# Twin rows in the last node block, edge-score products moved, deeper broadcasts

## The edit

- The left factor's last block is one matrix: rows 0 to 52 hold the high part of the last 53 nodes and rows 64 to 116 the low part; the adjacency rows stand twice. Rows 53 to 60 of each half hold the edge weights, against scores in rows 53 to 60. So the last block has one part to multiply, and what writes its rows makes two copies of 64.
- The edge-weight product goes into the bank of the last pair of node products, and is rounded with it.
- The scores are rounded in a small buffer, and five small transfers put them, and the twin rows, into the adjacency block ahead of its store.
- The score products run on VectorE in two halves; ScalarE lays out the attributes for them.
- The source numbers are broadcast into five buffers instead of two.
- The first ring has the order of the second (four nodes innermost).

```diff
             def block(g, b, part, hs=(0, 1), last_block=False):
-                for a in range(2):
+                for a in range(2 if b < NB - 1 else 1):
...
+        def copies_of(b, first=0):
+            at = (b - first) * P
+            if b < NB - 1:
+                return [(slice(0, P), slice(at, at + P))]
+            return [(slice(0, 64), slice(at, at + 64)), (slice(64, P), slice(at, at + 64))]
...
             def y_pair(l, p):
+                    for to, at in copies_of(b):
+                        for k in range(k0, 2):
+                            for a, w in ((0, 0), (0, 1), (1, 0)):
+                                last = T.matmul(y_bank(l, p)[to, i * F:(i + 1) * F], hT[:, a, k, at], whl[l % 2][:, w, 2 + k, :],
+                                                start=(k == 0 and a == 0 and w == 0), stop=(k == 1 and a == 1 and b < NB - 1))
+                if p == NP2 - 1:
+                    pe.wait_ge(ew_set, l + 1)
+                    pe.wait_ge(w_in, 16 * (1 if l == 0 else 2 * l + 2))
+                    for k in range(2):
+                        last = T.matmul(y_bank(l, p)[:, 0:F], ewl[:, k, :], wraw[:, k, :], start=False, stop=(k == 1))
...
+            def place_es(q, place):
+                sp.wait_ge(es_hi, q + 1)
+                sp.wait_ge(es_lo, q + 1)
+                last_rows = slot(place)[:, NB - 1, :]
+                for base in (0, 64):
+                    sp.dma_start(last_rows[base + ES_HI:base + ES_HI + 4, :], esh[0:4, :]).then_inc(es_placed, 16)
+                    sp.dma_start(last_rows[base + ES_LO:base + ES_LO + 4, :], esh[32:36, :]).then_inc(es_placed, 16)
+                sp.dma_start(last_rows[64:64 + TAIL, :], last_rows[0:TAIL, :]).then_inc(es_placed, 16)
...
                 def broadcast_low(j):
+                    if j >= BCAST:
+                        sp.wait_ge(sel_ready, 2 * (j - BCAST + 1))
                     if j >= 2:
-                        sp.wait_ge(sel_ready, 2 * (j - 1))
-                    sp.dma_start(slo_bc[j % 2], flat(slo_row, j * P * PIECE, [[0, P], [1, P * PIECE]])).then_inc(sel_in, 16)
-                    if j + 1 < PIECES:
-                        sp.wait_ge(sel_in, 16 * (j + 1))
+                        sp.wait_ge(sel_in[j % 2], 16 * (j // 2))
+                    sp.dma_start(slo_bc[j % BCAST], flat(slo_row, j * P * PIECE, [[0, P], [1, P * PIECE]])).then_inc(sel_in[j % 2], 16)
...
-                    G.tensor_tensor(prod[0:PA, :, :, :], md[0:PA, :, :].unsqueeze(1).broadcast_to((PA, 4, WD, P)), v,
-                                    ALU.mult).then_inc(prod_ready, 1)
...
                 def es_sum(q):
-                    dve.wait_ge(prod_ready, q + 1)
-                    V.tensor_reduce(esw[q][0:PA, :].rearrange("p (k r) -> p k r", r=WD), prod[0:PA, :, :, :], AX.X,
-                                    ALU.add).then_inc(esw_ready, 1)
+                    dve.wait_ge(awk_ready, q + 1)
+                    dve.wait_ge(md_ready, q + 1)
+                    for i in range(2):
+                        V.tensor_tensor(prod[0:PA, :, :, :], md[0:PA, :, :].unsqueeze(1).broadcast_to((PA, 2, WD, P)),
+                                        awk[0:PA, 2 * i:2 * i + 2, :].unsqueeze(2).broadcast_to((PA, 2, WD, P)), ALU.mult).then_inc(prod_ready, 1)
+                        dve.wait_ge(prod_ready, 2 * q + i + 1)
+                        last = V.tensor_reduce(esw[q][0:PA, 8 * i:8 * i + 8].rearrange("p (k r) -> p k r", r=WD), prod[0:PA, :, :, :],
+                                               AX.X, ALU.add)
...
-                    V.tensor_tensor(ring1[m % 2], iot_rep, slom[:, w0:w0 + BATCH].unsqueeze(1).broadcast_to((P, P, BATCH)), ALU.is_equal)
+                    for to, vals, n in ((ring1[m % 2], slom, P), (ring2[m % 2], key2, HC)):
+                        last = V.tensor_tensor(to, iot_rep[:, 0:n, 0:4].unsqueeze(1).broadcast_to((P, 4, n, 4)),
+                                               vals[:, w0:w0 + BATCH].rearrange("p (i u) -> p i u", u=4).unsqueeze(2).broadcast_to((P, 4, n, 4)),
+                                               ALU.is_equal)
...
-                            last = T.matmul(win_bank(n)[:, u * HC:(u + 1) * HC], ring1[m % 2][:, :, 4 * i + u],
+                            last = T.matmul(win_bank(n)[:, u * HC:(u + 1) * HC], ring1[m % 2][:, i, :, u],
```

More of the change, by code:

```diff
@@ L18 @@
 LASTW = N - (CH - 1) * CW
+ES_HI = TAIL
+ES_LO = TAIL + 4
+PLACES = 5
 GB = 5
@@ L40 @@
 HALF = 16
+BCAST = 5
 GBLK = 6
@@ L145, in build @@
         sent = cut(adj32, 16320, 368)
-        slo_bc = [cut(adj32, 16800 + 2048 * i, 2048, f16) for i in range(2)]
+        slo_bc = [cut(adj32, at, 2048, f16) for at in (16800, 18848, 14752, 12704, 10656)]
         oh_hi = [cut(adj32, 20896 + 400 * i, 400, f16).rearrange("p (e b) -> p e b", b=NB) for i in range(2)]
@@ L159, in build @@
         sel = [cut(adj32, 26432 + 400 * i, HALF * NB).rearrange("p (e b) -> p e b", b=NB) for i in range(2)]
-        prod = cut(adj32, 26432, 16 * P).rearrange("p (k r e) -> p k r e", r=WD, e=P)
+        prod = cut(adj32, 26432, 8 * P).rearrange("p (k r e) -> p k r e", r=WD, e=P)
+        awk = cut(adj32, 27456, 4 * P).rearrange("p (k e) -> p k e", e=P)
         esw = [cut(adj32, 28480 + 16 * i, 16) for i in range(CH)]
-        ring1 = [cut(adj32, 28672 + 1024 * i, 1024, f16).rearrange("p (c s) -> p c s", s=BATCH) for i in range(2)]
+        ring1 = [cut(adj32, 28672 + 1024 * i, 1024, f16).rearrange("p (i c u) -> p i c u", c=P, u=4) for i in range(2)]
         iot_rep = cut(adj32, 30720, 1024, f16).rearrange("p (c s) -> p c s", s=BATCH)
@@ L207, in build @@
         ident_h = sb("ident_h", [P, P], f16)
+        ident_2 = sb("ident_2", [P, 64], f16)
+        low_row = sb("low_row", [P, 1], i32)
+        real_row = sb("real_row", [P, 1], f32)
+        ew_row = sb("ew_row", [P, 1], f32)
         dtab = sb("dtab", [P, 2, NB], f16)
@@ L391, in _ @@
                 window_dinv(1)
[L392 to L397, removed]
-                    G.tensor_tensor(prod[0:PA, :, :, :], md[0:PA, :, :].unsqueeze(1).broadcast_to((PA, 4, WD, P)), v,
-                                    ALU.mult).then_inc(prod_ready, 1)
[L400 to L403, removed]
+                for q in range(2, CH):
+                    pool.wait_ge(md_ready, q - 1)
+                    window_dinv(q)
+                    pool.wait_ge(awk_ready, q - 1)
+                    window_att(q)
             def eyes(f):
@@ L418, in eyes @@
                     v = slot(g)[:, b, a:a + w]
-                    last = nc.gpsimd.tensor_tensor(v, v, ident_h[:, p0:p0 + w], ALU.add)
+                    last = nc.gpsimd.tensor_tensor(v, v, ident_h[:, p0:p0 + w] if b < NB - 1 else ident_2[:, :], ALU.add)
                 last.then_inc(eye_added, 1)
@@ L431, in _ @@
                         for k, b in enumerate(bs):
-                            r = rows_of(b)
-                            last = nc.gpsimd.tensor_tensor(xrow[0:r, b, :], xrow[0:r, b, :], vtmp[u % 4][0:r, k, :], ALU.add)
+                            last = nc.gpsimd.tensor_tensor(xrow[:, b, :], xrow[:, b, :], vtmp[u % 4][:, k, :], ALU.add)
                         last.then_inc(vsum_done, 1)
@@ L552, in _ @@
                     load_es(c, es_in)
-                    sp.wait_ge(es_hi, c + 1)
-                    sp.wait_ge(es_lo, c + 1)
+                    sp.wait_ge(gen_loaded, (c + 1) * len(gen_blocks))
+                    place_es(c, 0)
+                    sp.wait_ge(es_placed, 16 * PLACES * (c + 1))
+                    if c == CH - 1:
+                        store_twins(0)
                     sp.dma_start(adj_dram[:, c * CW:(c + 1) * CW].rearrange("(b p) n -> p b n", p=P), slot(0)).then_inc(gen_stored, 16)
@@ L585, in _ @@
                                  att.unsqueeze(1).broadcast_to((P, n, 4 * EC))).then_inc(att_parts, 16)
-                load_w(1, 0, 0)
+                sp.wait_ge(key_stored, 48)
                 for j in range(2, PIECES):
                     broadcast_low(j)
-                sp.wait_ge(att_parts, 32)
+                    if j == BCAST:
+                        load_w(1, 0, 0)
+                        sp.wait_ge(att_parts, 32)
+                for j in (PIECES - 2, PIECES - 1):
+                    sp.wait_ge(sel_in[j % 2], 16 * (j // 2 + 1))
                 load_bc(dinv)
@@ L607, in es_in_slot, with place @@
                     load_es(q, es_in)
+                def place(q):
+                    sp.wait_ge(win_kept, (q + 1) * KEEPS)
+                    place_es(q, q)
                 def keep(q):
-                    sp.wait_ge(es_hi, q + 1)
-                    sp.wait_ge(es_lo, q + 1)
+                    sp.wait_ge(es_placed, 16 * PLACES * (q + 1))
                     store_adj(q, adj_stored[q % SLOTS])
[L614 to L624, removed]
-                    if q == CH - 1:
[L626 to L636, removed]
+                    if q == CH - 1:
+                        store_twins(q)
                     if q >= SLOTS:
@@ L640, in _ @@
```

(143 more changed lines are left out.)

164 lines of the change are left out of this document (68 added, 96 removed).

## The program it belongs to

```python
# L0, five times:
edge_fea = concatenate([edge_attr[:, 3:] @ ew1[l], edge_attr[:, 0:3] @ ew2[l]], -1)
msg = norm[:, None] * (h[row] + edge_fea)          # norm = dinv[row] * dinv[col]
agg = segment_sum(msg, col)
h = relu(concatenate([h, agg], 1) @ mlp_w[l] + mlp_b[l]);  h = batch_norm(h)
# then
x = layernorm(x + L0(x)); x = layernorm(x + L1(x)); x = layernorm(x + L2(x)); x = layernorm(x + L3(x))
# L1: mean of h[col] over row;  L2: two normalized convolutions with self loops;  L3: sum of h[col] over row
```

## Baseline

| what | us |
|---|---|
| median of three runs | 1748.19 (1741.96 to 1748.4) |
| the profiled execution's own time | 1745.01 |
| its span | 1743.2 |
| TensorE busy (matmul) | 1609.3 (92%) |
| VectorE busy | 855.3 (49%) |
| ScalarE busy | 412.8 (24%) |
| GpSimd busy | 118.0 (7%) |
| TensorE busy, of the stretch 0 to 150 us | 94.74 |
| TensorE busy, of 150 to 300 us | 122.98 |
| TensorE busy, of 1260 to 1743 us | 470.13 |

### Its profile

The page is one execution under the profiler, slowest core; times in us unless marked ns, Lnnn a source line. Parts: engine busy times, 40 slices in busy tenths (PEclk is TensorE's granted clock), DMA queues, the critical chain, the costliest instruction groups (busy, mean ns, idle before and its releaser), DMA issues.

```text
span 1743.2 us, 23618 instructions
## 1 busy us (share of the span) xinstructions
PE 1609.3 (92%) x10003; PEld 951.6 (55%) x10003; DVE 855.3 (49%) x1666; ACT 412.8 (24%) x874; POOL 118.0 (7%) x116
## 2 busy tenths in 40 slices
PE   4767887998999999989999999789999999999997
PEld 3666554765555555555555555445555555555553
DVE  7876889556677862163116211653432223434332
ACT  2500333444210420041004100642221111222111
POOL 1000445000000000000000000000001111000000
PEclk8855988999999999999999999999999999999999
DMA  7544043436144216433442446736444444466600
GB/s 173 224 155 189 16 146 112 162 133 211 46 155 143 66 63 236 143 100 100 148 142 85 145 127 141 159 73 145 143 135 141 143 142 137 126 134 137 156 28 23
DMA packets 351335, 225.98 MB, mean 130 GB/s; under 512 B 174898, under 2 KB 347597, under 8 KB 349430
## 3 DMA queue, kind: packets, MB, share of 16 engines
q1 hardware_dynamic: 350214, 221.98, 42.1%
q0 software_dynamic: 1008, 2.41, 0.5%
HBM read 150.08 MB, written 34.16 MB: 106 GB/s over the span
## 4 chain that ended last, share of the span: by engine, by line
PE 82%; DVE 10%; ACT 3%; DMA 2%; issue 2%; POOL 0%; DVEq 0%; ACTq 0%; SPq 0%
PE ps L1566 65%; PE ps L1583 5%; PE ps L1550 4%; PE ps L1861 4%; PE ps L1713 4%; PE ps L1726 2%; DMA adj<-slo_row 2%; DVE adj L1220 1%; DVE adj L1221 1%; ACT adj L875 1%; DVE adj L1004 1%; ACT adj L885 1%; DVE dop L997 1%; DVE adj L1059 1%; DVE work L945 0%
## 5 line engine op out<-in xcount | busy, mean ns | idle before, releaser
L1566 PE MATMUL ps<-adj,work 128*128 128x448 f16 x4900 | 978.4, 355 | 7.0 <-DVE work L945 4.2
L1566 PEld LDWEIGHTS ps<-adj,work 128*128 128x128 f16 x4900 | 481.7, 99 | 428.3 <-issue 12.1
L1566 PE MATMUL ps<-adj 128*128 128x448 f16 x1400 | 267.5, 353 | 0.0
L1566 PEld LDWEIGHTS ps<-adj 128*128 128x128 f16 x1400 | 136.8, 98 | 126.0 <-issue 0.4
L1004 DVE TENSOR_TENSOR adj<-ps,adj 128x448 f32<-128x448 f32 x70 | 43.4, 620 | 322.5 <-PE ps L1566 322.4
L730 ACT ACTIVATE adj<-adj,fcol 128x448 f32<-128x448 f32 x70 | 46.3, 667 | 492.0 <-DVE adj L1007 491.9
L945 DVE SCALAR_TENSOR_TENSOR work<-ps,work 128x448 f16<-128x448 f32 (+3 forms) x75 | 43.1, 613 | 243.7 <-ACT work L920 240.6
L795 ACT ACTIVATE adj<-ps 128x400 f16<-128x400 f32 x196 | 93.1, 501 | 212.8 <-PE ps L1713 212.8
L1713 PE MATMUL ps<-adj 128*128 128x100 f16 x784 | 99.5, 274 | 23.0 <-DVE adj L1221 14.5
L1713 PEld LDWEIGHTS ps<-adj 128*128 128x128 f16 x784 | 85.3, 148 | 49.4 <-DVE adj L1221 17.9
L1550 PE MATMUL ps<-adj,work 128*128 128x256 f16 (+1 forms) x702 | 91.9, 283 | 16.6 <-DVE work L990 16.4
(11 more groups left out here) (164 smaller groups left out, 1062.8 us busy)
## 6 DMA issues: line engine op xcount, KB each, us to landing
adj<-adj_dram SPq DMA_DIRECT2D x42, 2800.0 KB, 10.4
adj_dram<-adj SPq DMA_DIRECT2D x7, 2800.0 KB, 10.9
adj<-slo_row SPq DMA_DIRECT2D x13, 1024.0 KB, 4.6
att_table<-adj SPq DMA_DIRECT2D x2, 3328.0 KB, 14.5
adj<-in_x SPq DMA_DIRECT2D x8, 640.0 KB, 8.9
adj<-in_L_gnn_mlp_w SPq DMA_DIRECT2D x10, 256.0 KB, 8.3
key_table<-adj SPq DMA_DIRECT2D x1, 1664.0 KB
dnv_table<-adj SPq DMA_DIRECT2D x1, 1664.0 KB
```

Of the source, the lines that this page charges most:

```text
L1566: last = T.matmul(acc[g % 2][h], part[:, a, b, h * P:(h + 1) * P], slot(g)[:, b, :], start=(b == 0 and a == 0), stop=ends)
```

## Timing with the edit

The edit saved 1.0% of the run time.

The change takes the kernel from 1747.29 to 1727.82 us (medians of four runs each), a ratio of 0.9895 with a 95% interval of 0.9878 to 0.9911: 19.5 us faster, where 45 were forecast. The profiled execution's span went from 1743.2 to 1725.2 us.

What follows compares the result with a forecast made beforehand. The prediction took the kernel as bound by the score lookup chain, layer 0's VectorE stalls beside GpSimd, and TensorE in 63 sparse products; 16, 13 and 16 us, together 45, off 1748.2 gave 1703 us, range 1680 to 1722.

Steps and rivals of the forecast that it cites:

- The lookup: Score lookup: five buffers take the broadcast off the path, VectorE's 4.7 us per piece then ends last; about 16 us saved.
- The sparse products: 63 TensorE-bound sparse products: two fewer matmuls each save 23.8 us, less doubled rows and moved edge-weight product; 16 us remain.
- the forecast's 0.66 us: Doubled rows in the sparse products: six small matmuls nine times, priced at 1.97 us for 18, 6 us together.
- Layer 0: Layer 0's windows: moving score products to VectorE removes about 33 us of stalls, adds 17 us; counted gain 13 us.
- The way to slower that the forecast named: Placing transfers queue behind the previous column group's store: six groups wait 14 us each, ending about 1787 us; slower chance 0.03.
- copies of edge rows: Layer 0 windows: added copies of edge rows give a little of the gain back, no separate size stated.

## Review

### Why the forecast came out wrong

The forecast was 45 us from three terms; 19.5 us came. Two terms held and one had the wrong sign.

**The lookup: right.** The forecast said that five buffers take the broadcast off the path, that VectorE's 4.7 us of work per piece then ends last, and that 16 us go. A piece takes 4.6 us after the change, and the first ring behind the lookup starts 14.4 us earlier, although the lookup began about 2 us later (its first one-hot stands on the chain of waits at 89.06 us, against 86.82). With two buffers put back alone that ring starts at 166.74 us, against 165.59 before the change, and the kernel takes 1744.8 us: the buffers alone carry this gain.

**The sparse products: right in the sum.** The forecast was 23.8 us from two products fewer, 0.38 us, in each of 63 groups, less 8 us for doubled rows and the moved edge-weight product: 16 us. From the dense product of layer 0's last group on, where 57 groups get shorter (21.7 us by 0.38), 14.0 us came. In the last four aggregations the copies of the last rows cost less than the forecast's 0.66 us (six more row products take 0.36 us, 2.62 to 2.98). But in the inner layers the copies and the edge-weight product (it stood between the layers before) together make the gap at the last pair 3.59 us instead of 2.28, which is 5.2 us in four layers.

**Layer 0: the step that failed.** The forecast set the stalls of VectorE beside GpSimd, 33 us, against the score products' 17 us on VectorE, and counted 13 us of gain. Both sizes on VectorE were right. Before the change six rings beside a GpSimd product took 5.2 to 6.4 us and a rounding of the scores 5.7, and without the stalls the same work between 145 and 302 us takes 34.2 us less. The products take two times 1.22 us, 2.4 for the estimated 2.5. The sum failed where it took a difference of two busy times on VectorE for a gain of the kernel: it put at nothing the new wait of VectorE for ScalarE's layout of the attributes. ScalarE lays them out behind windows that TensorE has still to make, VectorE waits for that layout in its fixed order and makes no ring, and TensorE then runs out of rings. This is the main cause of the missing gain: VectorE waits 17.4 us for the layout, TensorE's waits for rings grow from 14.5 to 25.2 us, and the stretch from the first ring behind the lookup to the dense product of layer 0's last group grew from 228.5 to 238.9 us. The granted clock fell with it, from 0.93 to 0.90 in the mean of that stretch.

Two runs show it. With six of the seven layouts placed one to three batches of windows earlier, and the same work, VectorE's wait is gone, TensorE's waits for rings fall to 11.1 us, the stretch takes 221.2 us at a clock of 0.94, and the kernel takes 1711.2. With the product put back on GpSimd, stalls and all, and no layout, the stretch takes 229.2 us and the kernel 1718.3. So, with the rest of the change the same, the move of the product cost 9.7 us of that stretch as it was ordered, and gave 8.0 once its input came in time.

Even those 8.0 us hardly came from the rings: TensorE waits 11.9 us for rings with the product on GpSimd and 11.1 with the earlier layouts, while its wait for a placement is 9.8 against 5.9 and its wait for ScalarE 6.3 against 4.5. In layer 0 the forecast had 15 us, 13 from the stalls and some 2 from fewer products, where 10.4 were lost, so 25.4 are missing: the earlier layouts bring back 17.7, and 7.7 stay missing.

The Trainium skill states, in SBUF — State Buffer, section "SBUF: two separate sides", that VectorE and GpSimd share a pair of ports as an exclusive lock, which a VectorE instruction with two inputs in SBUF contends for against a GpSimd instruction that reads SBUF, and which the one that starts first keeps to its end. By that rule a ring, which has two such inputs, waits out the GpSimd product. The trace of the kernel before agrees: a second ring that started about 1 us behind a GpSimd product of 6.58 us took 6.38 us and ended about 0.9 us after it, and the next one took 0.98 us (start us, length us):

```profile
217.61 6.58 POOL L398 TENSOR_TENSOR adj<-adj 112x2048 f32<-112x2048 f32 x1 [11.82 <-DVE adj L1250]
218.66 6.38 DVE L1221 TENSOR_TENSOR adj<-adj 128x1600 f16<-128x1600 f16 x1
...
227.35 0.98 DVE L1221 TENSOR_TENSOR adj<-adj 128x1600 f16<-128x1600 f16 x1
```

**The way to slower that the forecast named** was the placing transfers (which put the scores and the twin rows into the last block) behind the previous group's store, 14 us in six groups. It did not come so: TensorE waits once for a placement, 6.0 us before the last block of the first group, and without any placing the kernel takes 1721.0 us. That is a second, smaller part of the missing gain. The forecast took something off for the copies of edge rows, but gave it no size.

What stays open: with the layouts earlier, TensorE still waits 11.1 us for rings, 5.9 for the placement and 4.5 for ScalarE in this stretch. A kernel with both the layouts and the placing mended was not run, so whether the two gains add is not shown.

### What to carry to other kernels

When work moves to another engine, its length is half of the sum. The other half is what it waits for there: VectorE did its work in its fixed order here, one late input held up the rings behind it, and the place of six layouts of 1.1 us each on a third engine cost the kernel about 15 us (16.6 by the medians, 14 by the ratios). And time saved on one engine counts only as far as the engine that limits waits for it: of 34 us of stalls on VectorE, TensorE's waits for rings before the change were 14.5. Before such a move, write down for each new wait what its producer does just ahead of it; if that is work which the waiting engine itself has to feed, the two will run in turn instead of together.

### What the runs showed that was not expected

- Half-width products were cheap. Six more products of a 128x64 stationary, for the copies of the last rows, lengthen the row products by 0.36 us, 0.06 us each, where full-width ones take 0.109 (2.62 us for 24).
- One stop of TensorE cost twice. After 4.80 us without a product the granted clock read 0.50 for the next 4.4 us, and four sparse products that take 0.94 us in the timeline at full clock took 1.67.
- With two buffers only some of the broadcasts are waited for: between 103 and 119 us three sets of products follow each other at 6 us without one on the chain, and then the broadcasts of 4.55 and 4.26 us are back on it.
